# Three of the four partial sums of gate and up added on VectorE, output additions on GpSimd, output squares on ScalarE

## The chip, the cores and the metric

One core of one Trainium2 chip runs the whole program. The metric is device time in microseconds (us) of one launch. TensorE is written PE here (PEld is its weight loading), VectorE is DVE, ScalarE is ACT, GpSimd is POOL, and SP is the engine that issues all the DMAs spoken of.

## What is computed

The reference is one transformer block with modulation by a condition `c`: an attention half, and a feed-forward half with 4-bit weights. Only the second half is touched:

```python
h = _layernorm(x, axis=-1) * (1 + cb) + sb
gate_up = jnp.einsum('bsh,oh->bso', h, w_gu)      # w_gu: 4-bit values times a scale per group of 128 inputs
gate, up = (gate_up[..., :I], gate_up[..., I:])   # I = 1408
y = jnp.einsum('bsi,hi->bsh', jax.nn.silu(gate) * up, w_down)
rms = jnp.sqrt(jnp.mean(y * y, axis=-1, keepdims=True) + EPS)
x = x + gb * (y / rms)
```

There are 4 x 1024 tokens of 512 channels in float32. The 512 input channels make four scale groups, so each value of gate or up is a sum of four products, each with its own scale.

## The kernel before

The feed-forward half starts at about 1084 us of the span. Tokens are taken in 8 steps of 512. A step has 11 **windows** j = 0 to 10, one for each 128 of the 1408 hidden channels. A window has eight **units**: w is 0 (gate) or 1 (up), g is the scale group, and a unit is two matmuls into one of four PSUM banks (`bank`, handed out in turn, so a unit waits until the unit four before it has been taken out). PE takes the units in four pairs: (w0: g0, g2), (w0: g1, g3), (w1: g0, g2), (w1: g1, g3). After each pair come three matmuls of the down projection of the window two before (`down`, into one of the four accumulators `ps_y`).

Taking the units out (before the change): ACT copies g0 with its scale into `acc` and g1 into `second` (`evict`, L1821). DVE adds g2 and then g3 onto `acc` (L1936). POOL joins `acc` and `second` (`join`, L1677), for gate and for up. ACT takes the silu of gate (L1836), POOL multiplies it with up (`multiply`, L1684), ACT rounds the product to the matmul's type (`high`, L1831) and POOL takes the rest of it (`low`, L1670). The down matmuls need both.

In windows j = 3 to 6 of a step there is a ninth unit, "wo", of 12 matmuls: the attention output of the next step. DVE multiplies it with a gate (`gated`, L1892, which needs the tile `gate_of[GA]` to be loaded), adds it to x (`residual`, L1898, which needs x loaded) and takes statistics. In windows 8 and 9 DVE normalises (`normalise`, L1913). After window 10 PE transposes the normalised x (`turn`), DVE and ACT turn that into the matmul inputs (`hidden_full` L1918, `hidden_high` L1801, `hidden_low` L1924), PE runs the last down matmuls but one window, and then windows 0 to 2 of the next step. This stretch, from window 10 to window 2, is called the **seam**. There are 7 seams.

In the seam the finished step's output is also made: squares of `ps_y` are summed, two of the four by ACT (`square`, L1841) and two by DVE (`output_statistics`, `output_aggregate`, `mean_square`); POOL takes the power -1/2 (`root`); DVE scales each `ps_y` (`scaled`, L1963), which sets it free for PE, and adds it to x (`output`, L1969). Window 1 of a step has no down matmuls.

SP runs one queue in order. At the end of step t it stores the four output tiles, each behind its output addition (`store`, L1603). Behind these stores, at the start of the next step, come one gate tile (L1584) and then the four x tiles for the step after (`load_x`, L1598). The gate tile is `GA` in steps 1, 3 and 5 and `GB` in steps 2, 4 and 6. Each engine runs its own instructions in the order written.

Of the kernel before, what the change touches and what calls it, by code (L numbers as in the profile page):

```python
# [14 lines left out]
P = 128  # L15
# [42 lines left out]
def adaln_block(nc, x_in, wq_in, wk_in, wv_in, wo_in, gu_packed, gu_scales, dn_packed, dn_scales, c_in, wmod_in, out):  # L58
# [33 lines left out]
    with ExitStack() as whole:  # L92
# [1350 lines left out]
        with ExitStack() as ctx:  # L1443
# [21 lines left out]
            second = [sb(f"second{i}", [P, 2, TOK], F32) for i in range(2)]  # L1465
# [3 lines left out]
            yst = sb("yst", [P, 2, 6], F32)  # L1469
            ymv = sb("ymv", [P, 2, 2], F32)  # L1470
            ms = sb("ms", [P, NT], F32)
            rrms = sb("rrms", [P, NT], F32)
            o_tmp = [sb(f"o_tmp{i}", [P, D], F32) for i in range(2)]
# [9 lines left out]
            summed = sem("summed")  # L1483
# [6 lines left out]
            yst_self = sem("yst_self")  # L1490
            ymv_self = sem("ymv_self")
            meansq_done = sem("meansq_done")
# [16 lines left out]
            def freed_by_act(unit):  # L1509
                return unit[0] == "gu" and unit[3] < 2  # L1510
# [131 lines left out]
            def _(pool):  # L1642
# [11 lines left out]
                def root(t):  # L1654

                    pool.wait_ge(ss_done, 2 * t + 2)
                    fence(pool)
                    pool.tensor_scalar(ms[:, 0:2], ss[:, 0:2], 1.0 / D, RMS_EPS, ALU.mult, ALU.add).then_inc(ms_self, 1)
                    pool.wait_ge(meansq_done, 2 * t + 2)
                    fence(pool)  # L1660
                    pool.tensor_scalar(ms[:, 2:4], ss[:, 2:4], 1.0, RMS_EPS, ALU.mult, ALU.add).then_inc(ms_self, 1)  # L1661
                    pool.wait_ge(ms_self, 2 * t + 2)
                    fence(pool)
                    pool.tensor_tensor(rrms[:], ms[:], half_neg[:].broadcast_to([P, NT]), ALU.pow).then_inc(rrms_done, 1)
# [7 lines left out]
                def join(span, n, j, w):  # L1672

                    pool.wait_ge(act_freed, span.act_freed(("gu", j, w, 1)))
                    pool.wait_ge(dve_freed, span.dve_freed(("gu", j, w, 3)))
                    fence(pool)
                    pool.tensor_tensor(acc[j % 3][:, w, :], acc[j % 3][:, w, :], second[j % 2][:, w, :], ALU.add).then_inc(summed, 1)  # L1677

                def multiply(n, j):

                    pool.wait_ge(silu_done, IC * n + j + 1)
                    pool.wait_ge(summed, 2 * (IC * n + j) + 2)
# [16 lines left out]
                def steady(t, i, b, s, nb):  # L1699
                    span = Span(STEADY, t)  # L1700
                    for j in range(EARLY_J, IC):
                        window(span, t, j)
                        if j == WO_AT + NT:
                            norm(t + 1)
                    low(t, IC - 1)
                    for j in range(EARLY_J):
                        window(span, t + 1, j, ending=t)

                def closing(t, i, b):
                    for j in range(EARLY_J, IC):  # L1710
                        window(Span(CLOSING, t), t, j)
                    low(t, IC - 1)
                    root(t)

# [82 lines left out]
            def _(act):  # L1797
# [5 lines left out]
                def evict(span, n, j, w, g, reused):  # L1803
                    unit = ("gu", j, w, g)
                    act.wait_ge(filled, span.full(unit))
                    if g == 0 and w == 0:

                        if j >= 3:
                            act.wait_ge(act_lo, IC * n + j - 2)
                        elif reused:  # L1810
                            act.wait_ge(act_lo, IC * n)
                    elif g == 1:

                        if j >= 2:
                            act.wait_ge(summed, 2 * (IC * n + j - 2) + w + 1)
                        elif reused:
                            act.wait_ge(summed, 2 * IC * n)
                    fence(act)
                    o = g * OT + w * IC + j
                    to = acc[j % 3] if g == 0 else second[j % 2]  # L1820
                    act.activation(to[:, w, :], span.bank(unit)[:], ACT.Copy, scale=gsc[:, o:o + 1]).then_inc(act_freed, 1)  # L1821
# [11 lines left out]
                def silu(n, j):  # L1833
                    act.wait_ge(summed, 2 * (IC * n + j) + 1)
                    fence(act)
                    act.activation(acc[j % 3][:, 0, :], acc[j % 3][:, 0, :], ACT.Silu).then_inc(silu_done, 1)  # L1836
# [36 lines left out]
                def closing(t, i, b):  # L1873
                    for j in range(EARLY_J, IC):
                        window(Span(CLOSING, t), t, j, True)
                    high(t, IC - 1, True)
                    for a in range(2):
                        square(t, a)
# [4 lines left out]
            def _(dve):  # L1883
# [42 lines left out]
                def evict(span, n, j, w, g):  # L1926
                    unit = ("gu", j, w, g)
                    dve.wait_ge(filled, span.full(unit))
                    if g == 2:
                        dve.wait_ge(act_freed, span.act_freed(("gu", j, w, 0)))  # L1930
                    else:
# [6 lines left out]
                def output_statistics(t, a):  # L1938


                    dve.wait_ge(down_done, NT * (IC * t + IC - 1) + a + 1)
                    fence(dve)
                    dve.bn_stats(yst[:, a - 2, :], ps_y[a][:]).then_inc(yst_self, 1)  # L1943

                def output_aggregate(t, a):
                    dve.wait_ge(yst_self, 2 * t + a - 1)
                    fence(dve)
                    dve.bn_aggr(ymv[:, a - 2, :], yst[:, a - 2, :]).then_inc(ymv_self, 1)  # L1948

                def mean_square(t, a):  # L1950
                    z = a - 2
                    dve.wait_ge(ymv_self, 2 * t + z + 1)
                    fence(dve)
                    dve.scalar_tensor_tensor(out=ss[:, a:a + 1], in0=ymv[:, z, 0:1], scalar=ymv[:, z, 0:1], in1=ymv[:, z, 1:2],  # L1954
                                             op0=ALU.mult, op1=ALU.add).then_inc(meansq_done, 1)

                def scaled(t, b, a):
                    dve.wait_ge(rrms_done, t + 1)
                    dve.wait_ge(gb_loaded, (b + 1) * DMA)
                    if a >= 2:  # L1960
                        dve.wait_ge(o_done, NT * t + a - 1)
                    fence(dve)
                    dve.scalar_tensor_tensor(out=o_tmp[a % 2][:], in0=ps_y[a][:], scalar=rrms[:, a:a + 1], in1=gate_of[GB][:],  # L1963
                                             op0=ALU.mult, op1=ALU.mult).then_inc(yn_done, 1)

                def output(t, i, a):
                    dve.wait_ge(yn_done, NT * t + a + 1)
                    fence(dve)
                    dve.tensor_tensor(x1[i][:, a, :], x1[i][:, a, :], o_tmp[a % 2][:], ALU.add).then_inc(o_done, 1)  # L1969

                def window(span, n, j, following=None, ending=None):
                    finishing = ending is not None and j == 2
                    evict(span, n, j, 0, 2)
                    if ending is not None and j == 1:
                        for a in range(2, NT):
                            mean_square(ending[0], a)
# [5 lines left out]
                    if following is not None and WO_AT <= j < WO_AT + NT:  # L1982
# [4 lines left out]
                        residual(span, n + 1, i, a)  # L1987
                        evict(span, n, j, 1, 3)
# [4 lines left out]
                    if finishing:  # L1993
                        output(ending[0], ending[1], 2)
                    if following is not None and j in (XHAT_AT, XHAT_AT + 1):
                        normalise(n + 1, following[1], 2 * (j - XHAT_AT))
                    evict(span, n, j, 1, 3)
                    if ending is not None and j == 0:
                        for a in range(2, NT):
                            output_statistics(ending[0], a)  # L2000
                        for a in range(2, NT):
                            output_aggregate(ending[0], a)
                    if finishing:
                        output(ending[0], ending[1], 3)
                    if following is not None and j in (XHAT_AT, XHAT_AT + 1):
                        normalise(n + 1, following[1], 2 * (j - XHAT_AT) + 1)
                    if ending is not None and j == 1:
                        t, i, b = ending
                        for a in range(2):
                            scaled(t, b, a)  # L2010
                        for a in range(2):
                            output(t, i, a)
# [21 lines left out]
                def closing(t, i, b):  # L2034
                    for j in range(EARLY_J, IC):
                        window(Span(CLOSING, t), t, j)
                    for a in range(2, NT):
                        output_statistics(t, a)
                    for a in range(2, NT):
                        output_aggregate(t, a)  # L2040
                    for a in range(2, NT):
                        mean_square(t, a)
                    for a in range(NT):
                        scaled(t, b, a)
                        output(t, i, a)
# [27 lines left out]
```

## Time and profile before

| | |
|---|---|
| median of 3 runs | 1816.67 us (1811.74 to 1817.64) |
| time of the profiled execution | 1814.05 us |
| span of the profiled execution | 1812.3 us |
| PE busy over the span | 1727.4 us (95%) |
| DVE, ACT, POOL busy | 1203.4, 864.4, 842.9 us (66%, 48%, 47%) |

The span runs from the first to the last instruction; 1.75 us of the profiled time lie around it. "Busy" counts overlapping matmuls, whose ends are modelled, so 95% doesn't mean that PE works at its peak. In a timeline row an idle time and its releaser stand in brackets.

### The profile page before, as it was taken

What the parts mean: (1) busy time and instruction counts of PE and PEld (TensorE: products, weight loads), DVE (VectorE), ACT (ScalarE), POOL (GpSimd) and SP (SyncE); (2) the same over time, 40 slices, a digit from 0 to 9 for tenths busy, and PEclk for the clock granted to TensorE, in tenths of its full rate; (3) what the DMA queues carried; (4) which work ended last, traced back from release to release, by engine and by line L of the source; (5) the groups of instructions that cost most, each with busy time, mean ns of one, the idle gap of its engine ahead of it and who ended that gap; (6) DMA issues with size and microseconds to landing.
All of it is one profiled execution on the core that took longest, in us unless ns stands there. A gap on an engine that the chain in (4) does not pass through costs nothing. (4 is left out here: it accounts for less than half of the span.)

```text
span 1812.3 us, 30825 instructions
## 1 busy us (share of the span) xinstructions
PE 1727.4 (95%) x9682; PEld 1198.4 (66%) x9682; DVE 1203.4 (66%) x2664; ACT 864.4 (48%) x1646; POOL 842.9 (47%) x836
## 2 busy tenths in 40 slices
PE   8999999979999999999999889999999999999996
PEld 7786787755555555555555457777777777777775
DVE  5746678567777777777777445666666666666664
ACT  2322332245555555555555435545454545454553
POOL 3100000044444445444444425766666666666675
PEclk8999999989999999999999999999999999999998
DMA  7556655655555555554454215020202020202000
GB/s 282 198 192 225 228 193 173 205 115 137 124 134 138 122 129 136 128 126 114 123 127 105 84 60 142 24 77 25 77 24 76 24 77 24 76 24 76 1 24 24
DMA packets 156445, 198.85 MB, mean 110 GB/s; under 512 B 14322, under 2 KB 80882, under 8 KB 155774
## 3 DMA queue, kind: packets, MB, share of 16 engines
q1 hardware_dynamic: 155774, 196.48, 38.1%
q8 instruction: 66, 1.08, 0.3%
q14 instruction: 93, 0.76, 0.1%
q10 hardware_dynamic: 512, 0.53, 0.1%
HBM read 117.78 MB, written 78.66 MB: 108 GB/s over the span
## 5 line engine op out<-in xcount | busy, mean ns | idle before, releaser
L1318 ACT ACTIVATE probsT<-ps_st 128x512 f32<-128x512 f32 (+3 forms) x768 | 337.0, 492 | 280.0 <-PE ps_st L1179 235.2
L1742 PE MATMUL bank<-h_part,guT 128*128 128x512 f32 x1408 | 391.8, 399 | 21.7 <-DVE acc L1936 15.1
L1936 DVE SCALAR_TENSOR_TENSOR acc<-bank,gsc,acc 128x512 f32<-128x512 f32 x352 | 263.7, 749 | 185.8 <-ACT acc L1821 124.6
L1742 PEld LDWEIGHTS bank<-h_part,guT 128*128 128x128 f32 x1408 | 261.4, 189 | 99.7 <-DVE acc L1936 32.1
L1751 PE MATMUL ps_y<-dnT,act_part 128*128 128x512 f32 x1056 | 298.4, 395 | 14.1 <-POOL act_part L1670 8.3
L192 DVE CUSTOM_DVE_ANT_0 ps_r<-ps_r,lower 128x128 f32<-128x128 f32 (+1 forms) x480 | 224.9, 512 | 112.6 <-PE ps_r L179 108.9
L1677 POOL TENSOR_TENSOR acc<-acc,second 128x512 f32<-128x512 f32 x176 | 232.0, 1325 | 144.2 <-DVE acc L1936 142.8
L1179 PE MATMUL ps_st<-qstack,kstack 98*128 98x512 f32 (+2 forms) x768 | 285.3, 389 | 7.4 <-DMA qstack<-cT 6.2
L179 PE MATMUL ps_r<-kstack,qstack 96*128 96x512 f32 (+1 forms) x720 | 240.2, 365 | 0.0
L1179 PEld LDWEIGHTS ps_st<-qstack,kstack 98*128 98x128 f32 x768 | 143.9, 190 | 145.3 <-issue 70.2
L1751 PEld LDWEIGHTS ps_y<-dnT,act_part 128*128 128x128 f32 x1056 | 195.9, 188 | 66.6 <-POOL act_part L1670 13.1
L614 PE MATMUL ps_proj<-h_part,w_part 128*128 128x512 f32 x768 | 190.5, 400 | 1.0 <-DVE h_part L721 1.0
L195 DVE TENSOR_REDUCE mx<-ps_r 128x1 f32<-128x512 f32 x240 | 155.3, 682 | 44.3 <-PE ps_r L179 42.7
L1821 ACT ACTIVATE second<-bank,gsc 128x512 f32<-128x512 f32 x176 | 121.2, 688 | 111.8 <-PE bank L1742 111.3
L1094 POOL TENSOR_SCALAR_AFFINE_SELECT probsT<-probsT 128x512 f32<-128x512 f32 x128 | 81.6, 638 | 192.6 <-ACT probsT L1318 192.6
L1821 ACT ACTIVATE acc<-bank,gsc 128x512 f32<-128x512 f32 x176 | 119.7, 680 | 99.7 <-PE bank L1742 97.7
L614 PEld LDWEIGHTS ps_proj<-h_part,w_part 128*128 128x128 f32 x768 | 143.2, 190 | 36.3 <-DVE h_part L721 2.1
L1201 PE MATMUL ps_o<-probsT,v_sb 128*32 128x512 f32 (+3 forms) x1536 | 163.6, 497 | 2.7 <-ACT probsT L1318 0.8
L1199 PE MATMUL ps_sum<-probsT,ones 128*32 128x512 f32 (+3 forms) x1536 | 159.8, 486 | 0.0
L179 PEld LDWEIGHTS ps_r<-kstack,qstack 96*128 96x128 f32 x720 | 135.4, 191 | 24.6 <-DVE mx L195 8.8
L1670 POOL TENSOR_TENSOR act_part<-acc,act_part 128x512 fp32r<-128x512 f32 x88 | 113.6, 1291 | 75.9 <-ACT act_part L1831 73.2
L1684 POOL TENSOR_TENSOR acc<-acc 128x512 f32<-128x512 f32 x88 | 115.4, 1312 | 15.5 <-POOL acc L1677 14.5
(160 smaller groups left out, 2071.1 us busy)
## 6 DMA issues: line engine op xcount, KB each, us to landing
qstack<-q_hi SPq DMA_DIRECT2D x64, 256.0 KB, 4.4
kstack<-k_hi SPq DMA_DIRECT2D x64, 256.0 KB, 5.7
xh<-in_L_attn_x_dram SPq DMA_DIRECT2D x32, 256.0 KB, 4.8
q_hi<-qk_out SPq DMA_DIRECT2D x32, 256.0 KB, 2.3
q_lo<-qk_out SPq DMA_DIRECT2D x32, 256.0 KB, 2.6
k_hi<-qk_out SPq DMA_DIRECT2D x32, 256.0 KB, 2.0
k_lo<-qk_out SPq DMA_DIRECT2D x32, 256.0 KB, 2.4
v_rows<-v_out SPq DMA_DIRECT2D x32, 256.0 KB, 2.0
```

The lines of the kernel that those rows point to most:

```text
L179: ins = pe.matmul(bank[:, a * width:(a + 1) * width], qstack[m % 2][0:STACK_K, h, i * P:(i + 1) * P], kstack[m % 2][0:STACK_K, h, first:fi ...
L192: ins = dve.tensor_tensor_reduce(row, row, lower[:, HALF - valid:HALF], 1.0, 0.0 if i < QT - 1 else LOWEST, ALU.mult, ALU.max, accum_out=to)
L614: ins = pe.matmul(bank[:], w[:, c * P:(c + 1) * P], h, start=(z == 0), stop=(z == 3 * KC - 1))
L1179: pe.matmul(ps_st[u % RING][:, at:HALF], kstack[n % 2][0:ROWS, h, j * P:(j + 1) * P], qstack[n % 2][0:ROWS, h, half * HALF + at:(half + 1) ...
L1199: ins = pe.matmul(ps_sum[rows, cols:HALF], ones[:], probsT[blk % RING][:, h, cols:HALF], start=(j == 0), stop=last)
L1201: ins = pe.matmul(ps_o[rows, cols:HALF], v_sb[n % 2][:, j, rows], probsT[blk % RING][:, h, cols:HALF], start=(j == 0), stop=last)
L1318: act.activation(probsT[blk % RING][:, h, at:HALF], ps_st[u % RING][:, at:HALF], ACT.Exp).then_inc(exp_done, 1)
L1677: pool.tensor_tensor(acc[j % 3][:, w, :], acc[j % 3][:, w, :], second[j % 2][:, w, :], ALU.add).then_inc(summed, 1)
L1742: ins = pe.matmul(span.bank(unit)[:], guT[:, g, o:o + P], h_part[y][:, g, :], start=(y == 0), stop=(y == 1))
L1751: ins = pe.matmul(ps_y[a][:], act_part[x][:, j % 3, a * P:(a + 1) * P], dnT[y][:, j, :], start=(j == 0 and z == 0), stop=(j == IC - 1 and ...
L1821: act.activation(to[:, w, :], span.bank(unit)[:], ACT.Copy, scale=gsc[:, o:o + 1]).then_inc(act_freed, 1)
L1936: dve.scalar_tensor_tensor(out=a, in0=span.bank(unit)[:], scalar=gsc[:, o:o + 1], in1=a, op0=ALU.mult, op1=ALU.add).then_inc(dve_freed, 1)
```

## The change

- ACT takes out g0 alone. DVE adds g2, then g1, then g3 onto `acc`. The tile `second`, the semaphore `summed` and `join` are gone; silu and `multiply` wait for DVE's last addition.
- The four output additions (`output`) go from DVE to POOL: in a seam two behind `multiply` of window 1 and two behind `multiply` of window 2, and `o_tmp` has four buffers in place of two.
- ACT takes all four output squares; DVE's three small functions for two of them are gone, and `root` is one scaling and one power.

```diff
             def freed_by_act(unit):
-                return unit[0] == "gu" and unit[3] < 2
+                return unit[0] == "gu" and unit[3] == 0
...
-                def join(span, n, j, w):
...
+                def output(t, i, a):
+                    pool.wait_ge(yn_done, NT * t + a + 1)
+                    fence(pool)
+                    pool.tensor_tensor(x1[i][:, a, :], x1[i][:, a, :], o_tmp[a][:], ALU.add).then_inc(o_done, 1)
 
                 def window(span, n, j, ending=None):
                     if j:
                         low(n, j - 1)
-                    join(span, n, j, 0)
-                    join(span, n, j, 1)
-                    multiply(n, j)
+                    multiply(span, n, j)
                     if j == 0 and ending is not None:
-                        root(ending)
+                        root(ending[0])
+                    if j in (1, 2) and ending is not None:
+                        for a in (2 * j - 2, 2 * j - 1):
+                            output(ending[0], ending[1], a)
...
                 def window(span, n, j, reused, ending=None):        # ScalarE
                     evict(span, n, j, 0, 0, reused)
-                    evict(span, n, j, 0, 1, reused)
                     if j:
                         high(n, j - 1, reused)
                     evict(span, n, j, 1, 0, reused)
                     if j == 0 and ending is not None:
                         square(ending, 0)
-                    evict(span, n, j, 1, 1, reused)
                     if j == 0 and ending is not None:
                         square(ending, 1)
-                    silu(n, j)
+                        square(ending, 2)
+                    silu(span, n, j)
+                    if j == 0 and ending is not None:
+                        square(ending, 3)
...
                 def window(span, n, j, following=None, ending=None):   # VectorE
                     finishing = ending is not None and j == 2
                     evict(span, n, j, 0, 2)
+                    evict(span, n, j, 0, 1)
                     if finishing:
                         scaled(ending[0], ending[2], 2)
                     evict(span, n, j, 0, 3)
...
                         evict(span, n, j, 1, 2)
                         residual(span, n + 1, i, a)
+                        evict(span, n, j, 1, 1)
                         evict(span, n, j, 1, 3)
...
                 def closing(t, i, b):                                  # VectorE
                     for j in range(EARLY_J, IC):
                         window(Span(CLOSING, t), t, j)
...
                     for a in range(NT):
                         scaled(t, b, a)
-                        output(t, i, a)
```

## Rows read from the trace of the kernel before

**Rows 1.** Stretch, then per engine busy us (instructions), granted clock, DMA share, GB/s.
```profile
1300.00:1400.00 100.00, 95.91 (x413) 75.14 (x412) 64.09 (x94) 49.03 (x80) 65.20 (x54) 1.00 0.16 50
```
**Rows 2.** What weight loading waited for, 1347 to 1380 us: us, times, longest.
```profile
PEld bank L1742 <- DVE acc L1936: 4.0, 4, 1.9
PEld ps_y L1751 <- DVE o_tmp L1963: 1.6, 2, 1.3
PEld ps_y L1751 <- POOL act_part L1670: 1.2, 1, 1.2
```
**Rows 3.** Timeline of weight loading in that seam: start, us, what.
```profile
1342.10 0.88 PEld L1742 LDWEIGHTS bank<-h_part,guT 128*128 128x128 f32 x4
1343.03 0.65 PEld L1751 LDWEIGHTS ps_y<-dnT,act_part 128*128 128x128 f32 x3
...
1376.47 0.88 PEld L1742 LDWEIGHTS bank<-h_part,guT 128*128 128x128 f32 x4
```
**Rows 4.** Costliest groups: count, busy us, mean ns, idle before and its releaser.
```profile
L1936 DVE SCALAR_TENSOR_TENSOR acc<-bank,gsc,acc 128x512 f32<-128x512 f32 x352 | 263.7, 749 | 185.8 <-ACT acc L1821 124.6
```
**Rows 5.** Timeline of the same seam, all engines.
```profile
1349.03 0.42 PEld L1732 LDWEIGHTS bank<-ident,xhat 128*128 128x128 f32 x4 [0.26 <-ACT acc L1821]
1349.12 1.65 DVE L1936 SCALAR_TENSOR_TENSOR acc<-bank,gsc,acc 128x512 f32<-128x512 f32 x2 [2.46 <-ACT acc L1821]
...
1350.68 1.53 DVE L1918 TENSOR_SCALAR bank<-bank,modT 128x512 f32<-128x512 f32 x2
...
1355.28 1.49 DVE L1924 TENSOR_TENSOR h_part<-bank,h_part 128x512 fp32r<-128x512 f32 x2
...
1360.18 1.09 PE L1742 MATMUL bank<-h_part,guT 128*128 128x512 f32 x4
...
1360.95 0.69 ACT L1821 ACTIVATE second<-bank,gsc 128x512 f32<-128x512 f32 x1 [0.37 <-PE bank L1742]
...
1361.51 0.75 DVE L1936 SCALAR_TENSOR_TENSOR acc<-bank,gsc,acc 128x512 f32<-128x512 f32 x1 [0.61 <-PE bank L1742]
1361.54 0.59 ACT L1841 ACTIVATE sq<-ps_y 128x512 bf16<-128x512 f32 x1
...
1369.61 3.31 DVE L1969 TENSOR_TENSOR x<-x,o_tmp 128x512 f32<-128x512 f32 x2
```
**Rows 6.** Timeline behind that seam: last output addition, loads, their users.
```profile
1377.50 0.68 DVE L1969 TENSOR_TENSOR x<-x,o_tmp 128x512 f32<-128x512 f32 x1
...
1379.09 0.35 SPq L1584 DMA_DIRECT2D gate_of<-gates_all  x1
...
1379.79 2.16 SPq L1598 DMA_DIRECT2D x<-in_L_attn_x_dram  x4
...
1383.44 0.69 DVE L1892 TENSOR_TENSOR yg<-bank,gate_of 128x512 f32<-128x512 f32 x1 [3.05 <-PE bank L1742]
...
1384.99 0.68 DVE L1898 TENSOR_TENSOR x<-x,yg 128x512 f32<-128x512 f32 x1
```
**Rows 7.** DMA issues: count, KB each, median us from issue to landing.
```profile
x<-in_L_attn_x_dram SPq DMA_DIRECT2D x28, 256.0 KB, 4.6
```
**Rows 8.** Timeline of the end.
```profile
1791.94 1.30 POOL L1677 TENSOR_TENSOR acc<-acc,second 128x512 f32<-128x512 f32 x1 [0.18 <-DVE acc L1936]
...
1796.96 3.04 PE L1751 MATMUL ps_y<-dnT,act_part 128*128 128x512 f32 x12 [2.65 <-POOL act_part L1670]
...
1809.05 0.69 DVE L1969 TENSOR_TENSOR x<-x,o_tmp 128x512 f32<-128x512 f32 x1
```
**Rows 9.** Short stretches, TensorE alone: busy us (instructions), granted clock, DMA share, GB/s.
```profile
1080.00:1084.00 4.00, 0.00 (x0) 0.75 0.35 131
1084.00:1086.00 2.00, 1.86 (x5) 0.50 0.13 33
...
1088.00:1090.00 2.00, 2.00 (x8) 0.80 0.39 110
...
1797.00:1798.00 1.00, 1.00 (x5) 1.00 0.00 0
```

More of the change, by code:

```diff
@@ L1468, in adaln_block @@
             ss = sb("ss", [P, NT], F32)
-            yst = sb("yst", [P, 2, 6], F32)
-            ymv = sb("ymv", [P, 2, 2], F32)
             ms = sb("ms", [P, NT], F32)
             rrms = sb("rrms", [P, NT], F32)
-            o_tmp = [sb(f"o_tmp{i}", [P, D], F32) for i in range(2)]
+            o_tmp = [sb(f"o_tmp{i}", [P, D], F32) for i in range(NT)]
             bank = [ps(f"bank{i}", [P, TOK], F32) for i in range(BANKS)]
@@ L1654, in root @@
                 def root(t):
-                    pool.wait_ge(ss_done, 2 * t + 2)
+                    pool.wait_ge(ss_done, NT * t + NT)
                     fence(pool)
[L1658 to L1662, printed above, removed]
+                    pool.tensor_scalar(ms[:], ss[:], 1.0 / D, RMS_EPS, ALU.mult, ALU.add).then_inc(ms_self, 1)
+                    pool.wait_ge(ms_self, t + 1)
                     fence(pool)
@@ L1706, in steady @@
                     for j in range(EARLY_J):
-                        window(span, t + 1, j, ending=t)
+                        window(span, t + 1, j, ending=(t, i))
                 def closing(t, i, b):
@@ L1713, in closing @@
                     root(t)
+                    for a in range(NT):
+                        output(t, i, a)
                 bodies(pool, opening, steady, closing)
@@ L1811, in evict @@
                             act.wait_ge(act_lo, IC * n)
[L1812 to L1817, printed above, removed]
                     fence(act)
                     o = g * OT + w * IC + j
-                    to = acc[j % 3] if g == 0 else second[j % 2]
-                    act.activation(to[:, w, :], span.bank(unit)[:], ACT.Copy, scale=gsc[:, o:o + 1]).then_inc(act_freed, 1)
+                    act.activation(acc[j % 3][:, w, :], span.bank(unit)[:], ACT.Copy, scale=gsc[:, o:o + 1]).then_inc(act_freed, 1)
                 def high(n, j, reused):
@@ L1876, in closing @@
                     high(t, IC - 1, True)
-                    for a in range(2):
+                    for a in range(NT):
                         square(t, a)
@@ L1959, in scaled @@
                     dve.wait_ge(gb_loaded, (b + 1) * DMA)
-                    if a >= 2:
-                        dve.wait_ge(o_done, NT * t + a - 1)
                     fence(dve)
-                    dve.scalar_tensor_tensor(out=o_tmp[a % 2][:], in0=ps_y[a][:], scalar=rrms[:, a:a + 1], in1=gate_of[GB][:],
+                    dve.scalar_tensor_tensor(out=o_tmp[a][:], in0=ps_y[a][:], scalar=rrms[:, a:a + 1], in1=gate_of[GB][:],
                                              op0=ALU.mult, op1=ALU.mult).then_inc(yn_done, 1)
[L1966 to L1969, printed above, removed]
                 def window(span, n, j, following=None, ending=None):
@@ L1992, in window @@
                     evict(span, n, j, 1, 2)
-                    if finishing:
-                        output(ending[0], ending[1], 2)
                     if following is not None and j in (XHAT_AT, XHAT_AT + 1):
                         normalise(n + 1, following[1], 2 * (j - XHAT_AT))
+                    evict(span, n, j, 1, 1)
                     evict(span, n, j, 1, 3)
[L1998 to L2004, printed above, removed]
                     if following is not None and j in (XHAT_AT, XHAT_AT + 1):
@@ L2007, in window @@
                     if ending is not None and j == 1:
-                        t, i, b = ending
                         for a in range(2):
-                            scaled(t, b, a)
-                        for a in range(2):
-                            output(t, i, a)
+                            scaled(ending[0], ending[2], a)
                 def hidden(span, n, nb):
```

43 lines of the change are left out of this document (6 added, 37 removed).

## The prediction

> **What bounds the kernel now.** I read the table by stretches first. From 1300 to 1400 us PE is busy 95.91 us at the full granted clock, while DVE, ACT and POOL have 64, 49 and 65 [rows 1]. So PE sets the pace of the feed-forward half, and the change touches only engines beside it. It can gain no more than the time that PE waits for them. Next the waits of weight loading: one seam holds 4.0 us for DVE's additions, 1.6 for `scaled` and 1.2 for `low` [rows 2]; the six other seams show nearly the same list, and between seams there is almost nothing. Then the timeline of weight loading: four gate/up matmuls and the three down matmuls behind them go at 0.23 us each (0.93 us from 1342.10 to 1343.03), and from window 10 to the next step's window 3 pass 1376.47 - 1342.10 = 34.37 us [rows 3]. Without waits that stretch is 112 matmuls x 0.23 = 25.8 us and 16 transposes at 0.105 (four in 0.42 [rows 5]) = 1.7, together 27.5. So a seam loses 6.9 us, all 7 lose 48, and that is all there is to gain, with the end of the program.
>
> **The additions in a plain window.** Counted from the first matmul of a pair, ACT starts on a unit 0.77 us later and DVE on the second unit 1.33 later [rows 5]. ACT's copy takes 0.69, handing on 0.15 (two dependent additions take 1.65 = 2 x 0.75 + 0.15 [rows 5]). DVE can thus start g2 at 1.60, g1 at 2.50 and g3 at 3.40, done at 4.15. The banks are wanted again at 3.40, 4.60 and 5.06 (the unit four later), so each is free 0.9 us or more ahead. Three additions take 2.55 of the 3.22 us of two pairs. DVE goes from 3.0 to 4.5 busy us a window (two more additions at 749 ns [rows 4]), but this lies under PE's 6.45. The joins go: 2 x 1.30 us of POOL a window [rows 8], and silu starts earlier. In windows 3 to 6 (9.2 us) DVE has 4.5 us of additions and 2.3 of the attention residual; in 8 and 9 two normalisations more. Both fit with some tenths of slack, and I take them at nothing. If that cover fails, the cost is that of the late part: 0.4 us in one window of a step is what it costs now.
>
> **The seam**, walked with these durations; 0 is window 10's first matmul. Window 10 ends free of the joins: g3 of up is added by 7.37. DVE and ACT then make the next inputs; that chain takes 6.1 us now (1350.68 to 1356.77 [rows 5]), and as ACT and POOL no longer lag it ends at 13.3. PE has done the transposes and the 12 down matmuls by 10.9 and wants the last input at 12.8: it waits 0.5, against about 2.7 now, `low`'s 1.2 among it. Window 0 runs without a wait and ends at 17.7. Window 1 has 16 matmuls, 3.7 us, and now six additions, 0.90 apart: ACT, held up by four squares at 0.59 [rows 5], gives the first copy at 19.4, DVE adds until 22.1, and PE ends the window 1.2 late at 22.6. Up's additions end at 24.55 and the first `scaled` (0.74) at 25.25, where PE wanted that accumulator at 23.5: 1.7 more. Window 2 then runs through, since DVE has no output additions (3.31 us for two, beside a POOL that works on SBUF too [rows 5]) between its own. Window 3 starts at 30.8, not 34.37. **Gain 3.6 a seam, 25.0 for seven.**
>
> **What is moved past SP.** POOL's last two output additions stand behind `multiply` of window 2. Counted from window 3's first matmul (1376.70 now), g3 of up is added at 1.25, `multiply` runs from 1.43, and three operations at about 1.27 end at 5.2; now the last addition ends at 1378.18, at 1.5 [rows 6]. So the last store is ready 3.7 us later, and behind it in SP's queue stand the gate tile and the x tiles. In steps 1, 3 and 5 the gate is used by `gated` 5.26 us behind that addition (1378.18 to 1383.44, where it has just landed [rows 6]): at 10.5 in place of 6.7. DVE waits there, in order, and PE wants the bank of that unit for the window's last one, 35 matmuls in, at 7.8; it is free at 11.2. PE waits 3.4. In steps 2, 4 and 6 the first x tile is issued 1.6 behind the addition [rows 6] and lands 4.6 later [rows 7], at 11.4; `residual` now runs at 8.3 (1384.99 [rows 6]). Behind it stand two additions whose banks window 4 wants at 10.65 and 0.46 later: they are free at 12.8 and 13.75, and PE waits 2.1 + 0.3. **Cost 3 x 3.4 + 3 x 2.4 = 17.4.** No row shows these waits at such a length, so the bounds: nothing, if the loads land as early as they do now against their users, and 34, if each lands 2.8 us later than I take it. I take the value of these rows, since they are of the same queue with the same neighbours.
>
> **The end.** DVE's last addition is 0.5 later, one join of 1.30 and its 0.17 go from the chain, so the last down matmuls start 0.9 earlier than 1796.96 [rows 8]. The squares end 0.1 us later than now's first half but without DVE's statistics; root, four `scaled` and four additions on POOL at 1.27 end at 1807.65, where now it is 1809.74 [rows 8]. Gain 2.1. The opening waits for the down weights to land before step 0 goes on, and I take it at nothing.
>
> **A rule against the change.** An output addition on DVE takes 0.68 us alone [rows 6], and an addition of that size on POOL 1.30 [rows 8]. The Trainium skill, "GPSIMD Engine Reference", section 4.1, says to leave two-input elementwise work to VectorE, as GpSimd is about twice as slow. By that rule the four additions of a step cost 4 x (1.30 - 0.68) = 2.5 us more; by the seam's row (3.31 for two) they cost POOL less than they cost DVE there. The trace agrees with the rule on the bare durations and not on the place.
>
> **The sum**: 25.0 + 2.1 - 17.4 = 9.7 us faster than the profiled 1814.05: 1804.4. That execution lies 2.6 under the median of the runs, within their spread of 5.9; I add half of it and forecast 1806. About 0.3% (5.5 us) is what a measurement of this kernel can tell from no change.
>
> **The rivals.** (1) The loads are not late: a step's stores go out early enough, and only the gains are left, 1814.05 - 27.1 + 1.3 = 1788. For it: now no `residual` waits for its tile. Against it: the gate now lands just as it is used [rows 6], and 3.7 us have no cover. 0.13. (2) The stalls in steps 1, 3 and 5 bring the clock down. From 1080 to 1084 us PE had no matmul, and the granted clock was 0.50 (1.2 GHz) when it began, and 0.80 in the mean from 1088 to 1090, so some 4.8 us of work went at half speed [rows 9]; after 2.65 us without a matmul at the end [rows 8] it stayed at 1.00 (2.4 GHz) [rows 9]. A stall of 3.4 lies between. Half speed for 4.8 us costs 2.4, three times 7: 1813, no change. 0.15. (3) Slower: the loads behind the late stores cost more than the gains. Stores of tiles 2 and 3, the gate and four x tiles now meet with the first attention loads; each us by which they land later is a us of PE in 6 steps. From 1.6 us (9.7 / 6) on, the change loses; with 2.5 it is 1804.4 + 15 + 1.3 = 1821. For it: DVE, which must wait, stands in front of all PE's banks and now has half as much work again to catch up. Against it: now every x tile is there when its user comes. 0.20. That leaves 0.52 for the forecast.
>
> **How the numbers follow.** The forecast's own range is 1800 to 1811, by 0.5 us a seam in the walk and 0.7 in each late load. The range 1792 to 1819 reaches towards (1) and into (3). Faster: 0.48 of the forecast's and all of (1), 0.61; same: (2) and the rest, 0.19; slower 0.20.
>
> **What would show it.** Right: no wait for `low` behind the transposes; a seam of 30 to 31 us; DVE's `gated` in window 3 of steps 1, 3 and 5 waiting for the gate tile by some 4 us, and `residual` in 2, 4 and 6 for x by 3; the last output addition some 5 us into window 3. Wrong: waits for DVE's additions in windows 4 to 9, where I see slack; PE held in window 1 by much more than 1.2 us; output additions on POOL well over 1.3 us; a granted clock under 1.00 behind a stall. If the loads don't wait at all, (1) holds.

## The result, and the profile after

The changed kernel takes 1812.03 us in the median of 20 runs (1808.2 to 1818.12), the kernel before 1815.6 beside it (20 runs, 1810.64 to 1825.08). The ratio is 0.9983, with a 95% interval of 0.9976 to 0.9991: 1.6 to 4.4 us faster. Forecast were 9.7 us. The profiled execution took 1809.92 us, its span is 1807.8. From the page, busy time and the group that answers to [rows 4]:

```profile
PE 1724.5 (95%) x9682; PEld 1203.3 (67%) x9682; DVE 1269.2 (70%) x2760; ACT 762.5 (42%) x1502; POOL 652.5 (36%) x684
...
L1923 DVE SCALAR_TENSOR_TENSOR acc<-bank,gsc,acc 128x512 f32<-128x512 f32 x528 | 395.0, 750 | 124.9 <-ACT acc L1805 60.3
```

DVE's additions went from 352 to 528 at the same 750 ns. POOL lost 190 us of busy time, ACT 102, DVE gained 66, and PE, which sets the pace, has as much to do as before.

What weight loading waited for over the whole feed-forward half (1090 to 1812 us; us, times, longest), before:

```profile
PEld bank L1742 <- DVE acc L1936: 32.1, 39, 2.0
PEld ps_y L1751 <- POOL act_part L1670: 13.1, 9, 3.1
PEld ps_y L1751 <- DVE o_tmp L1963: 10.1, 13, 1.3
```

and after:

```profile
PEld bank L1733 <- DVE acc L1923: 22.0, 31, 2.3
PEld ps_y L1742 <- DVE o_tmp L1929: 12.4, 6, 2.2
PEld bank L1733 <- DVE yg L1877: 10.0, 3, 3.4
PEld bank L1733 <- DVE h_part L1909: 5.6, 13, 0.7
PEld ps_y L1742 <- POOL act_part L1660: 2.1, 1, 2.1
```

The waits for `low` are gone but for one at the end of the program, and the waits for additions are fewer. New are three waits of some 3.4 us for `gated` (yg). The timeline of weight loading answers to [rows 3]: window 10, the seam's `scaled` wait, window 3, and then window 3's last units.

```profile
1340.08 0.88 PEld L1733 LDWEIGHTS bank<-h_part,guT 128*128 128x128 f32 x4
...
1353.77 0.30 PEld L1733 LDWEIGHTS bank<-h_part,guT 128*128 128x128 f32 x2 [0.67 <-DVE h_part L1909]
...
1366.09 0.53 PEld L1742 LDWEIGHTS ps_y<-dnT,act_part 128*128 128x128 f32 x3 [2.24 <-DVE o_tmp L1929]
...
1371.51 0.88 PEld L1733 LDWEIGHTS bank<-h_part,guT 128*128 128x128 f32 x4
...
1382.93 0.50 PEld L1733 LDWEIGHTS bank<-h_part,guT 128*128 128x128 f32 x2 [3.36 <-DVE yg L1877]
1383.53 1.18 PEld L1742 LDWEIGHTS ps_y<-dnT,act_part 128*128 128x128 f32 x3
1384.81 1.60 PEld L1733 LDWEIGHTS bank<-h_part,guT 128*128 128x128 f32 x4
1386.45 0.65 PEld L1742 LDWEIGHTS ps_y<-dnT,act_part 128*128 128x128 f32 x3
```

The seam takes 1371.51 - 1340.08 = 31.43 us, where it was 34.37. Then PE stops for 3.36 us, and behind that the same three down matmuls take 1.18 where they otherwise take 0.65. Short stretches of TensorE alone say why (busy us, instructions, granted clock, DMA share, GB/s):

```profile
1380.00:1382.00 2.00, 0.01 (x1) 1.00 0.77 264
1382.00:1384.00 2.00, 1.06 (x3) 0.74 0.80 303
1384.00:1386.00 2.00, 2.00 (x6) 0.50 0.18 43
1386.00:1388.00 2.00, 2.00 (x9) 0.91 0.76 226
```

The clock falls to its lower level (1.2 GHz) just as PE has work again. The timeline of all engines shows where the stop comes from, and answers to [rows 6]:

```profile
1374.37 2.54 POOL L1672 TENSOR_TENSOR x<-x,o_tmp 128x512 f32<-128x512 f32 x2
...
1377.82 0.35 SPq L1577 DMA_DIRECT2D gate_of<-gates_all  x1
...
1382.19 0.69 DVE L1877 TENSOR_TENSOR yg<-bank,gate_of 128x512 f32<-128x512 f32 x1 [6.31 <-DMA gate_of<-gates_all]
```

The last output addition ends at 1376.91, 5.2 us into window 3 (forecast: 5.2; before: 1.5). The gate tile can't be issued ahead of the stores, and DVE stands before it for 6.31 us with the additions of two banks behind it. In steps 2, 4 and 6 it stands in the same way before `residual` for an x tile; in step 2 weight loading has waited 2.35 us when the bank behind that is free. What DVE waited for over the half, then weight loading in step 2:

```profile
DVE yg L1877 <- DMA gate_of<-gates_all: 18.8, 3, 6.4
...
DVE x L1883 <- DMA x<-in_L_attn_x_dram: 9.0, 3, 3.2
```

```profile
1292.67 0.30 PEld L1733 LDWEIGHTS bank<-h_part,guT 128*128 128x128 f32 x2 [2.35 <-DVE acc L1923]
```

**Where the time went**, on the profiled pair, by the time from one step's first transpose to the next one's. A step consists of a seam part (first transpose to the first "wo" unit) and a part with the windows from 3 on.

| part | before | after | after less before |
|---|---|---|---|
| up to the first transposes (1166.63, 1163.73) | | | -2.9 |
| six seam parts | 185.24 | 169.70 | -15.5 |
| six parts from "wo" to the transposes | 360.39 | 379.42 | +19.0 |
| last transposes to the end of the span | 100.04 | 94.95 | -5.1 |

Of the first line 2.8 us arise ahead of the feed-forward half, which begins at 1084.11 before and at 1081.31 after: that isn't the change's. So in this pair the change gives -1.6 us: 15.5 less in six seam parts and 5.1 less in the seventh seam and the end, of which 19.0 are paid back between "wo" and the transposes.

### The profile page after: what moved, and what is told of

Read it like the earlier page. It is cut to its first block and busy times, and to the rows that moved or that the text cites. A ratio compares the mean times of both kernels' runs of the same rounds, so it can differ in the third digit from the quotient of the medians.

```text
span 1807.8 us, 30186 instructions
## 1 busy us (share of the span) xinstructions
PE 1724.5 (95%) x9682; PEld 1203.3 (67%) x9682; DVE 1269.2 (70%) x2760; ACT 762.5 (42%) x1502; POOL 652.5 (36%) x684
## 5 line engine op out<-in xcount | busy, mean ns | idle before, releaser
L1923 DVE SCALAR_TENSOR_TENSOR acc<-bank,gsc,acc 128x512 f32<-128x512 f32 x528 | 395.0, 750 | 124.9 <-ACT acc L1805 60.3
L1742 PEld LDWEIGHTS ps_y<-dnT,act_part 128*128 128x128 f32 x1056 | 198.2, 189 | 61.4 <-DVE o_tmp L1929 12.4
L1815 ACT ACTIVATE act_part<-acc 128x512 fp32r<-128x512 f32 x88 | 55.6, 632 | 122.5 <-POOL acc L1667 113.6
L519 ACT ACTIVATE qk_out<-ps_proj 128x512 fp32r<-128x512 f32 x64 | 38.3, 598 | 149.8 <-PE ps_proj L614 139.8
```

What stands on the lines that cost most here:

```text
L1742: ins = pe.matmul(ps_y[a][:], act_part[x][:, j % 3, a * P:(a + 1) * P], dnT[y][:, j, :], start=(j == 0 and z == 0), stop=(j == IC - 1 and ...
L1923: dve.scalar_tensor_tensor(out=a, in0=span.bank(unit)[:], scalar=gsc[:, o:o + 1], in1=a, op0=ALU.mult, op1=ALU.add).then_inc(dve_freed, 1)
```

## The experiments

The theory was that of the prediction: PE gains in the seams, the late last stores hold back the gate and x tiles, and DVE's waiting for these stops PE. Its rivals were that POOL's additions or ACT's squares cost by themselves, and, once the stalls were seen with a lowered clock behind them, that the clock costs as much as the stalls or nothing. Every kernel was timed against the kernel before on the same chip, whose median is given.

**Three additions alone** (before: 1814.26). The kernel before with the first part of the change; squares and outputs stay as they were.

```diff
...
+                    evict(span, n, j, 0, 1)
...
-                    join(span, n, j, 0)
-                    join(span, n, j, 1)
...
```

> The kernel before with the first part of the change alone: three additions on DVE, no joins; two squares as statistics on DVE and the four output additions on DVE as before. Theory: the end of the joins and of low's lag is what shortens the seams; DVE's statistics (2.4 us a seam) now stand ahead of window 1's additions and cost about 1.5 us a seam against the run with four squares on ACT (1796): about 1807 us (1802 to 1811; 0.996 of before). Rival (the squares' place doesn't matter, since ACT needs that time too): 1796 us.

Measured: 1806.14 us (1805.21 to 1807.49), ratio 0.9958 [0.9942, 0.9975]. The additions on DVE alone give 8 us, more than the whole change. The seam part is 29.6 to 30.0 us here, and in the seam weight loading waits longest for `scaled` (1.9 us), which stands on DVE behind the statistics and window 1's additions.

**The changed kernel with the output additions back on DVE** (before: 1814.83).

```diff
-                    pool.tensor_tensor(x1[i][:, a, :], x1[i][:, a, :], o_tmp[a][:], ALU.add).then_inc(o_done, 1)
...
+                    dve.tensor_tensor(x1[i][:, a, :], x1[i][:, a, :], o_tmp[a][:], ALU.add).then_inc(o_done, 1)
...
```

> The changed kernel with its output additions back on DVE at their old places (two behind scaled in window 1, two between the additions of window 2); three additions on DVE, no joins and four squares on ACT stay. Theory: the stores go out about 2 us into window 3, so the loads are in time and the 22 us of steps 1 to 6 come back; but the two additions of 0.7 to 1.6 us each stand ahead of window 2's, and each of seven seams gets 1 to 2 us longer. About 1800 us (1795 to 1805; 0.991 of before). Rival (the output additions on DVE are what the seam of the kernel before loses, the joins are not): the seams fall back to 34 us and the time to that of before, 1815.

Measured: 1796.33 us (1796.0 to 1799.9), ratio 0.9898 [0.9881, 0.9915]. That is as expected. From the kernel with three additions alone it differs by the squares (and by the four buffers of `o_tmp`): 0.9958 - 0.9898 = 0.6%, some 11 us, come from giving all squares to ACT; the two ratios are from different chips, so this may be off by 4 us. And of the three parts of the change the output additions, where the change puts them, are the one that costs: 0.9983 against 0.9898, 15 us.

**The output additions alone on POOL** (before: 1814.83): the reverse of the run before. The kernel before, with `output` on POOL behind `multiply` of windows 1 and 2, as in the change.

```diff
...
+                    if j in (1, 2) and ending is not None:
+                        for a in (2 * j - 2, 2 * j - 1):
+                            output(ending[0], ending[1], a)
...
```

> The kernel before with one part of the change alone: its output additions on POOL behind multiply, with four o_tmp buffers; joins, two additions on DVE and the old squares stay. Theory (late loads): POOL still has two joins a window, so multiply of window 2 ends 4.1 us into window 3 and the last output addition at 6.7; the gate lands at 11.9 and x at 12.9 us, PE stalls 4.8 us in steps 1, 3, 5 and 3.3 in 2, 4, 6, with 1.5 of lower clock each time, 33 us in all; each seam gains about 2 as DVE loses its output additions, 14 in all. About 1834 us (1825 to 1842; 1.01 of before). Rival (moving the output additions off DVE is the good part of the change, and the loads are hidden when DVE has only two additions per half window): faster than before by 5 to 14 us.

Measured: 1845.36 us (1844.25 to 1849.04), ratio 1.0173 [1.0152, 1.0193]: slower as expected, but beyond the upper end of what was expected. Timeline of weight loading in step 3:

```profile
1396.58 0.50 PEld L1752 LDWEIGHTS bank<-h_part,guT 128*128 128x128 f32 x2 [5.23 <-DVE yg L1902]
1397.17 1.18 PEld L1761 LDWEIGHTS ps_y<-dnT,act_part 128*128 128x128 f32 x3
1398.45 1.61 PEld L1752 LDWEIGHTS bank<-h_part,guT 128*128 128x128 f32 x4
1400.16 1.18 PEld L1761 LDWEIGHTS ps_y<-dnT,act_part 128*128 128x128 f32 x3
1401.44 1.51 PEld L1752 LDWEIGHTS bank<-h_part,guT 128*128 128x128 f32 x4
1402.99 0.64 PEld L1761 LDWEIGHTS ps_y<-dnT,act_part 128*128 128x128 f32 x3
```

From 1396.58 to 1402.99, 6.4 us, PE does 16 matmuls that take 16 x 0.23 = 3.7 otherwise. So a stall of 5.2 us costs 7.9, and the lowered clock adds half again to it. From "wo" to the transposes steps 1, 3 and 5 take 68.2 us where it was 60.1, three times 8.1; steps 2, 4 and 6 give 9.1 more, six seam parts 3.3 less: 30.1 of the 30.5 us. Joins, `low` and output additions in one queue make POOL's last output addition later still than in the change: it ends 33.3 us behind the step's first transpose, in the change 30.1 to 30.4 where the clock stayed up. Alone, this part is a loss; what of its size the expectation had too low, the stall or the clock, isn't told apart by this run.

**Outputs ahead of `multiply` in window 2** (before: 1814.83). The changed kernel; POOL's last two output additions move past one multiplication.

```diff
+                    if j == 2 and ending is not None:
+                        for a in (2, 3):
+                            output(ending[0], ending[1], a)
                     multiply(span, n, j)
-                    if j in (1, 2) and ending is not None:
-                        for a in (2 * j - 2, 2 * j - 1):
+                    if j == 1 and ending is not None:
+                        for a in (0, 1):
                             output(ending[0], ending[1], a)
```

> The changed kernel with one move: in window 2 POOL runs the two output additions ahead of multiply, not behind it. POOL is free there from 1.1 us before window 3 to 1.4 us behind its start, and both scaled tiles are ready 1.3 us before it, so the last addition should end about 1.5 us into window 3, as in the kernel before, and not 5.2. Theory (late loads, and a lower granted clock behind the stalls): the waits of DVE for the gate tile and for x go, with them PE's stalls in windows 3 and 4 of steps 1 to 6 and every granted clock under 1.00 there; from the first of the seven stretches of four attention units to the fifth window the step takes 18.5 us as before, not 21 to 23.3; the time falls by some 22 us against the changed kernel, to about 1790 us (0.986 of before). Rival (three additions per half window are simply too much for DVE in windows 3 to 6, which carry the residual too): the waits stay in another form and the time stays within 4 us of the changed kernel's 1812.

Measured: 1791.61 us (1788.74 to 1792.81), ratio 0.9875 [0.9858, 0.9891]. Timeline, all engines, of the same step as above:

```profile
1366.88 0.35 SPq L1577 DMA_DIRECT2D gate_of<-gates_all  x1
...
1369.20 2.77 PEld L1718 LDWEIGHTS bank<-woT,attn_part 128*128 128x128 f32 x12
...
1372.64 0.69 DVE L1880 TENSOR_TENSOR yg<-bank,gate_of 128x512 f32<-128x512 f32 x1 [2.29 <-PE bank L1718]
```

The gate is issued 2.32 us ahead of "wo" (after: 1377.82, 3.09 behind 1374.73), and `gated` waits for PE's own unit, as it should. From "wo" to the transposes every step takes 59.65 us. Weight loading waited over the whole half:

```profile
PEld bank L1736 <- DVE acc L1926: 14.3, 26, 0.6
PEld ps_y L1745 <- DVE o_tmp L1932: 12.4, 6, 2.2
```

The waits for `gated` are gone, and of those for additions the 22.0 - 14.3 = 7.7 us that stood behind a waiting `residual`.

**The queue's order instead** (before: 1814.26). The changed kernel with POOL untouched; SP takes the gate of steps 1, 3 and 5 ahead of the stores, and each x tile right behind the store that frees it.

```diff
...
+                    if s == 0 and not isinstance(t, int):
+                        sp.wait_ge(x1_done, NT * (t + 1) + NT)
+                        fence(sp)
+                        load_gate(GA, b + 1, ga_loaded)
...
+                        if not isinstance(t, int) or t + 2 < FSTEPS:
+                            load_x(t + 2, i, a)
...
```

> The changed kernel with only SP's queue in another order: the gate tile GA is loaded ahead of the stores of the step before, and each x tile for the step after next directly behind the store that frees its buffer, not behind all four stores. POOL's output additions stay where the change puts them, the last one 5.2 us into window 3. Theory (it is the place of the loads in the queue behind the late stores that stalls DVE, not the late additions on POOL as such): no wait for the gate or the first x tile is left, and the time is that of the run with the additions ahead of multiply, 1791 us (1788 to 1795; 0.987 of before). Rival (POOL's additions behind multiply hold up low, silu or the next windows as well): part of the 20 us stays, 1800 us or more.

Measured: 1792.03 us (1790.71 to 1796.73), ratio 0.9884 [0.9866, 0.9902]. The stores are as late as in the change and POOL's order is the same, but the gate stands ahead of them and each x tile behind its own store alone: 59.65 to 60.03 us from "wo" to the transposes. Two different edits with nearly the same effect show the cause: the late store is harmless, what queues behind it isn't.

**TensorE kept busy in the stall** (before: 1814.83). The changed kernel; ahead of the seventh unit of window 3, 10 matmuls (6 in steps 2, 4 and 6 and in step 0) are repeated into the bank that the unit then writes.

```diff
+                    for _ in range(idle):
+                        pe.matmul(span.bank(unit)[:], guT[:, g, o:o + P], h_part[0][:, g, :], start=True, stop=True)
...
```

> The changed kernel with extra matmuls into the bank of the seventh gate/up unit of window 3 ahead of its real ones, which overwrite them: 10 in steps 1, 3 and 5 and 6 in steps 0, 2, 4 and 6 (2.3 and 1.4 us). They change no result and lie in time that PE would stand still, but in step 0, where they cost 1.4 us. The loads stay as late. Theory (about 7 us of the loss is a granted clock of 0.50 behind the stalls, that is twice the time for 6 to 12 matmuls, some 1.5 us each time): the stalls get shorter by the extra matmuls, the clock stays at 1.00 in windows 3 and 4, and the time falls by 3 to 6 us, to about 1807. Rival (the slow matmuls behind the stalls are not from the clock but from loads that contend with PE for memory): they stay slow, and the time rises by 1 to 2 us, to 1813 or 1814.

Measured: 1808.73 us (1807.44 to 1811.82), ratio 0.9972 [0.9958, 0.9987]. The added matmuls cost nothing where the stall covers them, and the clock stays up behind the stalls. Steps 1 to 6 of the changed kernel's profiled execution, 16 us each around the stall, TensorE alone:

```profile
1192.00:1208.00 16.00, 13.00 (x57) 1.00 0.47 147
1283.00:1299.00 16.00, 13.92 (x53) 0.89 0.43 148
1374.00:1390.00 16.00, 13.08 (x50) 0.89 0.45 147
1467.00:1483.00 16.00, 14.35 (x54) 0.89 0.42 148
1560.00:1576.00 16.00, 13.25 (x58) 1.00 0.45 147
1650.00:1666.00 16.00, 14.05 (x60) 1.00 0.51 149
```

The same stretch in two steps of the kernel with the added matmuls, whose other four also read 1.00 (one seam, ahead of step 1, has a fall here too, behind 2.24 us of waiting for `scaled`):

```profile
1376.00:1392.00 16.00, 15.46 (x68) 1.00 0.43 147
1466.00:1482.00 16.00, 15.79 (x67) 1.00 0.44 149
```

To tell its 3 us from the spread of the runs, both kernels ran again in five rounds on one chip (before: 1813.79), with a third: **the same matmuls where no stall covers them**, in the kernel with the outputs ahead.

> The changed kernel once more, beside the two that follow on the same chip. About 0.998 of before, 1811 us. Both theories expect in its trace stretches behind the stalls of steps 1 to 6 where the granted clock is 0.50.

> The changed kernel with the extra matmuls in its stalls once more (10 in window 3 of steps 1, 3 and 5, 6 in steps 0, 2, 4 and 6, without effect on the result), to be compared on one chip. Theory (some 5 us of the loss of the changed kernel is a granted clock of 0.50 behind its stalls): 2 to 4 us less than the changed kernel beside it, though step 0 pays 1.4 us more. Rival (the clock costs nothing here): 1 to 2 us more than it.

> The same extra matmuls in the kernel whose output additions of window 2 stand ahead of multiply, so that there is no stall for them to lie in; without effect on the result. Theory: they cost their full 3 x 2.3 + 4 x 1.4 = 12.5 us there, 1804 us (1801 to 1807), which shows that in the changed kernel they cost little because they fill its stalls. Rival (the extra matmuls are cheap anyway): 1792 to 1796 us.

Measured: changed kernel 1811.03 us (1808.02 to 1816.08), ratio 0.9987 [0.9977, 0.9998]; with the matmuls 1807.97 (1806.73 to 1809.38), 0.9968 [0.9957, 0.998]; matmuls without a stall 1806.63 (1804.94 to 1809.52), 0.9962 [0.9949, 0.9976]. More work made the program 3.1 us faster (in 80 of the 84 pairs of one run of each the changed kernel is the slower), although step 0, which has no stall, pays 6 x 0.23 = 1.4 for it. Without a stall to hide in, the same matmuls cost (0.9962 - 0.9875) x 1814 = 16 us over the kernel without them, where I expected some 12 (the trace has 12.6 of it: 2.32 in each odd step, 1.40 in each other; the two ratios are from different chips, and the rest lies within their intervals). So the stalls keep their length, and what the matmuls save is the clock behind them. The means of the granted clock over a whole run say the same: 0.975 to 0.981 in the 12 runs of the changed kernel, of which the three at 0.975 took 1814.2 to 1816.1 us and the two at 0.981 1808.0 and 1809.3; 0.980 to 0.983 in the 7 runs with the matmuls.

The profile of the changed kernel from these rounds is of the fastest of its runs. Only step 6 has a lowered clock there; its parts from "wo" to the transposes are 62.92, 62.20, 62.95, 61.90, 63.07 and, in step 6, 63.62. That gives the stalls without the clock: (62.92 + 62.95 + 63.07) / 3 - 59.65 = 3.33 us in steps 1, 3 and 5, and 62.05 - 59.65 = 2.40 in steps 2 and 4.

**The first two `scaled` earlier** (before: 1814.26). The kernel with the outputs ahead; in window 1 DVE does `scaled` between up's additions.

```diff
                     evict(span, n, j, 1, 2)
+                    if ending is not None and j == 1:
+                        scaled(ending[0], ending[2], 0)
...
                     evict(span, n, j, 1, 1)
+                    if ending is not None and j == 1:
+                        scaled(ending[0], ending[2], 1)
                     evict(span, n, j, 1, 3)
...
-                    if ending is not None and j == 1:
-                        for a in range(2):
-                            scaled(ending[0], ending[2], a)
```

> The changed kernel with the two output additions of window 2 ahead of multiply, and with scaled of the first two accumulators moved in window 1 from behind DVE's six additions: the first behind up's g2, the second behind up's g1. Theory: the seam's largest wait, 2.2 us of PE for the first scaled at the start of window 2, goes but for 0.1 to 0.3, since the root is ready 1 us before and the additions that move back are wanted only 1.5 us later; with seven seams and a lower clock behind that wait in one or two of them 14 to 17 us, to about 1776 us (1772 to 1781; 0.979 of before). Rival (DVE is full in window 1, so that the wait moves to the additions behind): 1788 to 1792, as without the move.

Measured: 1786.15 us (1785.56 to 1790.21), ratio 0.9844 [0.9828, 0.9861]: 10 us more than expected. Waits of weight loading over the half:

```profile
PEld bank L1736 <- DVE acc L1926: 24.0, 39, 0.9
PEld bank L1736 <- DVE h_part L1912: 5.6, 13, 0.7
PEld bank L1736 <- DVE yg L1880: 4.2, 3, 1.5
PEld ps_y L1745 <- POOL act_part L1660: 2.1, 1, 2.1
PEld ps_y L1745 <- DVE o_tmp L1932: 2.1, 7, 0.3
```

The wait for `scaled` went from 12.4 to 2.1 us, but the additions behind it are later in turn (14.3 to 24.0), so the seam part is 27.0 and not as short as hoped; and PE, now earlier, meets loads that are no earlier: `gated` waits again, and from "wo" to the transposes steps 1 to 6 take 59.9 to 60.95 us.

**Both** (before: 1813.78): outputs ahead, `scaled` early, and the queue's order.

> The changed kernel with all three moves: output additions of window 2 ahead of multiply, the first two scaled earlier in window 1, and SP's queue with the gate tile ahead of the stores and each x tile behind its own store. Theory: the shorter seam of the run with scaled moved (27.0 us from the transposes to the first attention unit) brought the wait for the gate and x back, some 1.2 us in each of six steps, as window 3 now begins earlier against POOL's last addition; with the queue's new order these waits go: 1786 - 7 = 1779 us (1775 to 1783; 0.980 of before). Rival (the additions on DVE, not the loads, fill up windows 3 and 4 there): 1786 us, as without the queue's order.

Measured: 1782.46 us (1780.29 to 1782.99), ratio 0.9821 [0.9802, 0.9841], within the expected range. All six seam parts are 27.0 us and all six others 59.65. TensorE alone, the stretch of [rows 1]:

```profile
1300.00:1400.00 100.00, 98.87 (x431) 1.00 0.16 50
```

It is the fastest version here, some 30 us faster than either of the two kernels.

## Why the prediction was right and wrong

**Right: what bounds, and the plain windows.** In the period from 1345 to 1440 us weight loading waits for nothing but the seam's items and `gated`. Windows 4 to 9 carry their two more additions for nothing, and the part up to the first transposes, from the start of the feed-forward half, is 82.42 us where it was 82.52.

**Right: where the stall goes.** The place of the last output addition (5.2 us into window 3) and DVE's waits for the gate in odd and for x in even steps came as walked: `gated` ran at 10.45 us in step 3 (walk: 10.5), `residual` at 11.54 in step 2 (walk: 11.4). DVE idled 6.3 us ahead of `gated` and not some 4, as the 3.05 that it waited there for PE before are part of it. The load term was 3 x 3.4 + 3 x 2.4 = 17.4 us; with the clock up it measures 3 x 3.33 + 3 x 2.40 = 17.2. Rival (1), that the loads aren't late, falls with that; rival (3), in which each lands at least 1.6 us later than walked, too.

**Nearly right: the seam.** The walk gave 30.8 us and a gain of 3.6; the seam above shows 31.43, as the last input is 0.67 late and not 0.5, and `scaled` 2.24 and not 1.7. In the mean a period without stalls and without a lowered clock is (527.64 - 1.9) / 6 = 87.6 us in the kernel with the outputs ahead (1164.08 to 1691.72, one lowered seam of 1.9 taken off), against (1712.26 - 1166.63) / 6 = 90.9 before: 3.3 a seam, 23.1 in seven, 1.9 short of 25.0. The end gave 5.1 - 3.3 = 1.8 us, forecast 2.1.

**The step that failed: the sum was made as if TensorE had its full clock behind every wait.** By the terms as measured so far the change should give 23.1 + 1.8 - 17.2 = 7.7 us; it gives 3.6. The clock was there as rival (2), with a chance of 0.15, only for steps 1, 3 and 5, and with 2.4 us each. Its mechanism is the one that the runs show, on other terms: in the profiled execution steps 2, 3 and 4 fell to the lower level, with parts that are 1.6, 1.5 and 1.5 us longer than the same parts in the run in which they didn't, and so did the seam between steps 4 and 5, behind a wait of 2.25 for `scaled` (29.76 us in place of 27.85). That makes 6.5 us in this execution, and 7.7 - 6.5 = 1.2 stands beside the 1.6 that the profiled pair gives. The runs with added matmuls give its size behind the stalls in the median: 3.1 + 1.4 = 4.5 us, and 7.7 - 4.5 = 3.2 agrees with the 3.6 measured, though the 3.1 is uncertain by about 2 us. [Rows 9] had a fall behind 4 us without a matmul and none behind 2.65; I took 3.4 to be nearer to the harmless one, and didn't look at 2.4 at all. A granted clock under 1.00 behind a stall was among the prediction's own signs of being wrong, and it is the one that came. That rival (2)'s time, 1813, is so close to the 1812 measured is partly luck: its 3 x 2.4 = 7.2 us for the clock are 2.7 more than the 4.5, and the seams gave 1.9 less than it took for them. So the result lies inside the range, but of the 9.7 us that the sum gave only 3.6 came: about 4.5 went to the clock, and some 2 are what the seams and the end fell short.

**The rule that was weighed.** The trace agrees with the Trainium skill, "GPSIMD Engine Reference", section 4.1, on the bare durations: an output addition on POOL takes 1293 ns in the median of its 32 (1261 to 1318), on DVE 0.68 us. By the rule the additions belong on DVE. Measured on one chip, the kernel with them on DVE takes 1796.33 us and the one with them on POOL ahead of the multiplication 1791.61: POOL's slower additions are better, since nothing waits for them there and DVE is what the seam waits for. In the place that the change gave them they cost 15 us against DVE. Between the two places on POOL the additions are equally fast, so their speed decides nothing there. The prediction's second price, 3.31 us for two additions on DVE, no longer holds once the joins are gone: in the kernel before, the 14 output additions that ran beside `join` or `multiply` on POOL for 1.2 us or more took 1.61 to 1.77 us each, the other 18 at most 0.79; in both kernels above without joins and with the additions on DVE, none of the 32 took more than 0.78. So of the 4.85 us that the four took of DVE in the seam shown, the first part of the change gives back 2.05 by itself, and only 2.8 were left for the move to POOL to save.

## What to carry to other kernels

Whoever moves an operation to an idle engine also moves what its result lets go: look for its store, and for every load that stands behind that store in the same queue, and ask when each is used. Such a delay can be undone in two ways, by putting the operation ahead of work that can wait, or by taking the load out from behind the store; here each gave back all of it, but for 0.4 us in a step at most. And a wait of TensorE is to be priced with the chance of a lowered clock behind it, even one of 2 us.

## What was not expected of the hardware

The granted clock fell behind waits that are shorter than the one at the start of the feed-forward half, and not each time. In the changed kernel's profiled execution 3.44 us of waiting in step 1 left it at 1.00, and 3.36 in step 3 brought it to 0.50. In step 4 it fell behind two waits of 1.92 and 0.60, with two matmuls between. Timeline of weight loading in steps 1 and 4, then short stretches of TensorE alone in step 4:

```profile
1200.21 0.30 PEld L1733 LDWEIGHTS bank<-h_part,guT 128*128 128x128 f32 x2 [3.44 <-DVE yg L1877]
1200.56 0.65 PEld L1742 LDWEIGHTS ps_y<-dnT,act_part 128*128 128x128 f32 x3
...
1476.54 0.30 PEld L1733 LDWEIGHTS bank<-h_part,guT 128*128 128x128 f32 x2 [1.92 <-DVE acc L1923]
```

```profile
1476.00:1478.00 2.00, 1.30 (x4) 1.00 0.40 116
1478.00:1480.00 2.00, 2.00 (x7) 0.63 0.58 172
1480.00:1482.00 2.00, 2.00 (x6) 0.52 0.00 0
1482.00:1484.00 2.00, 2.00 (x11) 1.00 0.00 0
```

In the seams with a wait of 2.2 for `scaled` it fell in some: one of six in the changed kernel's first profile and none in its second, one of six with the outputs ahead, one of six with the added matmuls, two of six with the queue's order; with both edits, where that wait is 0.3, in none. A fall costs 1.5 to 1.9 us in the changed kernel and 2.7 in step 3 of the kernel with the outputs alone on POOL. What decides in which step of which execution it comes is open: no run here tells.
